# Gated cross-attention with a gated FFN: the selection as transposes into two banks one step later, and the query chunks spread over four steps of the fill

## The chip, the cores and the metric

The kernel runs on one core of one Trainium2 chip. The metric is device time in microseconds (us) of one execution, lower is better. Before the change three runs gave 1384.29 us as the median (1379.42 to 1387.55). Another execution was profiled; its own time was 1379.85 us, with a span of 1378.1 us.

## The reference

```python
x   = x + tanh(g_xattn) * xattn(layernorm(x), ctx)    # x 32x56x256, ctx 32x1500x256
x   = x + tanh(g_ffn)   * ffn(layernorm(x))
xattn: q = x @ Wq.T ; k, v = ctx @ Wk.T, ctx @ Wv.T, interleaved  # 32 heads of 8 channels
       q = rmsnorm(q); k = rmsnorm(k)
       out = softmax(q k^T * 8 ** -0.5) v
ffn:   gating = softmax(x @ W_gate.T); top-1 of 16 heads picks one shared k and v
       y = causal softmax(q k_shared^T / 4) v_shared
```

Everything is float32 at the inputs and the output. Nearly all the work is in the first line: for each of 32 batches, 1500 context rows are projected to keys and values, and 32 heads of 56 queries attend to them.

## The kernel before

The context of a batch is cut into 12 tiles of 125 rows. Two tiles make a pair (`u`), so there are 192 pairs (`NU`), and 12 pairs (a "selection period") belong to two batches, which are one token tile `t` of the 16. Every engine runs its own program, an endless list written out by Python loops over `u`; the engines meet only through semaphores. There is no scheduler: what an engine does is in exactly the order of its loop, and a wait holds up everything behind it on that engine.

A step `u` of the main loop handles several pairs at different stages. TensorE (lines 1160 to 1184) transposes the context of pair `u + 5` into the bank `XC` (`context_transpose`, L1060), projects pair `u + 4` to keys and values in the banks `Y` and `XK` (`project`, L1099), and does the scores of pair `u` (`score`, L1121) and the weighting of pair `u - 1` (`weigh`, L1136). ScalarE (L799 to L824) splits the context into a high part (`cth`, L709), drains the projections (L762, L767) and does the exponentials (L780, L786). VectorE (L986 to L1019) makes the low part of the context (`ctl`, L921), copies and normalises the keys (L926, L930, L938, L951, L956). GpSimd does the root of the keys (L631 to L645) and repeats a part of them (L652). The SyncE queue loads context and transposes keys and queries by DMA.

The weighted sums of two batches pile up in the bank `PV` over 12 steps. Then ScalarE copies them out to `pvs` (`weighted_out`, L795), and TensorE brings them back to one row per query: the selection (`select`, L1144 to L1154), at the end of the step with `u % 12 == 0`. It multiplies each of eight slices of `pvs`, as the loaded operand, by 36 columns of the identity, into the bank `Y`. VectorE copies `Y` to `got` (`end_got`, L962), and the next projection into `Y` waits for that copy (L1168). The reciprocal, the weighting, the residual and the statistics follow, one in each of the next steps. There are 15 selections in the loop and one behind it.

The queries are made in eight chunks of two token tiles. A chunk is: transpose of the rows (L1069), copy (L714), projection (L1081), square and copy out (L737, L738), mean of squares (L891, L893), estimate of the root by Ln and Exp (L718, L722), four GpSimd steps (L656 to L666), normalisation (L899), cast to float16 (L728), low part (L906), repeat on GpSimd (L671), DMA transpose (L584). The first three chunks (`Q_ALONE = 3`) run ahead of the loop. The other five run in its first steps, the fill (`u` from -6), when scores and exponentials have not begun; each chunk uses two neighbouring steps, its normalisation, cast and low part all in the second.

## Time and profile before

| | before |
|---|---|
| median of 3 runs | 1384.29 us |
| lowest, highest | 1379.42, 1387.55 us |
| the profiled execution's own time | 1379.85 us |
| its span | 1378.1 us |
| TensorE busy | 1303.8 us (95%) |
| ScalarE busy | 1150.8 us (84%) |
| VectorE busy | 923.7 us (67%) |
| GpSimd busy | 655.9 us (48%) |

Steps of the loop can be told apart in the trace by the start of the context transposes (L1060), four at a time. Apart from the filling at the start and the FFN behind the loop, the span is a row of 184 such steps. A weight load (PEld) is listed apart from its matmul (PE); where loads and matmuls alternate, the start of one load to the start of the next group's load is what the group costs TensorE, since the end of a matmul overlaps the next.

### The profile page before, as it was taken

Reading aid. Unit: us, or ns where it says so; the run is one execution under the profiler, and the core shown is the slowest. Engines: PE = TensorE matmul, PEld = TensorE weight load, DVE = VectorE, ACT = ScalarE, POOL = GpSimd, SP = SyncE. Lnnn points to the kernel's source line nnn. Section 1 sums busy time; section 2 is a strip of 40 time slices with the busy share of each in tenths; the row PEclk is TensorE's granted clock in tenths of the full one; section 3 lists DMA queues with packets and bytes.
Section 4 is the critical chain, followed back from the end, with each engine's and each line's share of the span. In section 5 each row is a group of like instructions: output and inputs, shape, how many; then the busy total and the mean of one; then the engine's idle time right before and its main releaser. Section 6 shows DMA issues by size and latency. Waiting matters only on the chain.

```text
span 1378.1 us, 61589 instructions
## 1 busy us (share of the span) xinstructions
PE 1303.8 (95%) x26218; PEld 1007.1 (73%) x26218; DVE 923.7 (67%) x1799; ACT 1150.8 (84%) x2388; POOL 655.9 (48%) x1475
## 2 busy tenths in 40 slices
PE   4679999999999999999999999999999999987997
PEld 3457777777777777777777777777777777765775
DVE  7566676766666666666676767676666666653886
ACT  3559899898989898989898989989898989874555
POOL 3354454544544454545454545455444545442443
PEclk9889999999999999999999999999999999998999
DMA  6479667995689677967796779767776788660000
GB/s 145 79 135 136 128 139 136 123 140 126 135 120 143 128 133 120 140 133 135 120 137 126 144 130 132 139 128 137 124 138 129 134 125 141 129 101 1 15 19 25
DMA packets 478891, 163.54 MB, mean 119 GB/s; under 512 B 425227, under 2 KB 478619, under 8 KB 478622
## 3 DMA queue, kind: packets, MB, share of 16 engines
q1 hardware_dynamic: 478622, 159.61, 67.6%
q8 instruction: 211, 3.46, 1.0%
q14 instruction: 58, 0.48, 0.1%
HBM read 52.86 MB, written 1.84 MB: 40 GB/s over the span
## 4 chain that ended last, share of the span: by engine, by line
PE 87%; ACT 5%; issue 3%; DVE 2%; POOL 2%; DMA 1%; SPq 0%; POOLq 0%; ACTq 0%
PE PV L1136 21%; PE Y L1099 20%; PE XK L1099 19%; PE S L1121 9%; PE XC L1060 7%; PE Y L1150 2%; ACT prob L780 2%; PE Y L469 2%; PE PV L515 1%; PE S L489 1%; PE XK L465 1%; PE S L504 1%; DMA gates<-in_g_ffn_dram 1%; ACT v L762 1%; PE S L1081 1%
## 5 line engine op out<-in xcount | busy, mean ns | idle before, releaser
L780 ACT ACTIVATE prob<-S 125x1344 f32<-125x1344 f32 x384 | 498.1, 1297 | 2.2 <-PE S L1121 2.2
L652 POOL COPY kp<-kp 128x1024 f16<-128x1024 f16 x192 | 200.6, 1045 | 310.2 <-DVE kp L956 310.2
L1136 PE MATMUL PV<-prob,v 125*27 125x168 f32 (+1 forms) x9216 | 336.6, 294 | 0.5 <-ACT prob L780 0.5
L1136 PEld LDWEIGHTS PV<-prob,v 125*27 125x27 f32 (+1 forms) x9216 | 259.1, 104 | 37.7 <-ACT prob L780 0.7
L921 DVE TENSOR_TENSOR ctl<-XC,cth 128x512 fp32r<-128x512 f32 x192 | 132.7, 691 | 152.2 <-ACT cth L709 152.2
L1121 PEld LDWEIGHTS S<-q_t,kt 32*128 32x128 f16 x10752 | 113.4, 91 | 130.9 <-issue 129.1
L938 DVE TENSOR_TENSOR khat<-kc,kr 128x512 f32<-128x512 f32 x192 | 152.6, 795 | 29.1 <-POOL kr L645 19.0
L1121 PE MATMUL S<-q_t,kt 32*128 32x56 f16 x10752 | 154.5, 184 | 16.8 <-issue 8.0
L926 DVE COPY kc<-XK 128x256 f32<-128x256 f32 x192 | 81.6, 425 | 128.4 <-ACT ksq L767 128.4
L638 POOL TENSOR_TENSOR kmh<-kme,c_half 128x64 f32<-128x64 f32 x192 | 66.2, 345 | 166.6 <-ACT kr L774 166.6
L1099 PE MATMUL Y<-w_hi,cth 128*128 128x512 f32 x384 | 142.7, 454 | 1.3
L786 ACT ACTIVATE prob<-XK 125x448 f32<-125x448 f32 x192 | 106.0, 552 | 38.1 <-PE XK L1121 22.2
L956 DVE TENSOR_TENSOR kp<-khat,kp 128x512 f16<-128x512 f32 x192 | 133.0, 693 | 6.6
L930 DVE TENSOR_REDUCE kms<-ksq 128x64 f32<-128x512 f32 x192 | 129.8, 676 | 0.0
L1060 PE MATMUL XC<-ident,cx 128*128 128x128 f32 x768 | 126.1, 287 | 3.0 <-DVE ctl L921 2.9
L709 ACT CAST cth<-XC 128x512 fp32r<-128x512 f32 x192 | 114.3, 595 | 13.5 <-PE XC L1060 13.5
L1099 PE MATMUL XK<-w_hi,cth 128*128 128x512 f32 x384 | 123.0, 402 | 0.7 <-DVE kc L926 0.7
L1099 PE MATMUL Y<-w_lo,cth 128*128 128x512 f32 x384 | 123.2, 403 | 0.0
L1099 PE MATMUL Y<-w_hi,ctl 128*128 128x512 f32 x384 | 123.2, 402 | 0.0
L1099 PE MATMUL XK<-w_lo,cth 128*128 128x512 f32 x384 | 121.9, 399 | 0.0
L1099 PE MATMUL XK<-w_hi,ctl 128*128 128x512 f32 x384 | 120.7, 395 | 0.0
L631 POOL TENSOR_TENSOR kme<-kms,c_eps 128x64 f32<-128x64 f32 x192 | 81.5, 425 | 66.6 <-DVE kms L930 64.1
(151 smaller groups left out, 2275.4 us busy)
## 6 DMA issues: line engine op xcount, KB each, us to landing
cx<-in_ctx_dram SPq DMA_DIRECT2D x384, 125.0 KB
kt<-kp SPq DMA_TRANSPOSE x384, 4.0
xs<-in_x_dram SPq DMA_DIRECT2D x4, 448.0 KB
out_dram<-xs SPq DMA_DIRECT2D x32, 56.0 KB
wn_qkv<-in_L_ffn_W_qkv_dram SPq DMA_DIRECT2D x1, 768.0 KB, 11.1
xs<-in_x_dram SPq DMA_DIRECT2D x4, 64.0 KB
wn_q<-in_L_xattn_Wq_dram SPq DMA_DIRECT2D x1, 256.0 KB, 7.6
wn_kv<-in_L_xattn_Wk_dram SPq DMA_DIRECT2D x1, 256.0 KB, 7.2
```

The lines of the kernel that those rows point to most:

```text
L652: nc.gpsimd.tensor_copy(parts[:, :, 2:4], parts[:, :, 0:2]).then_inc(kp_done, 1)
L709: nc.scalar.copy(cth[:, u % C_BUFS], x_pair).then_inc(cth_ready, 1)
L780: nc.scalar.activation(dst, S[0:MT, 0:3, 0:CHUNKS_K * N], ACT.Exp, scale=DH ** -0.5).then_inc(exp_main, 1)
L786: nc.scalar.activation(prob[0:MT, T % P_BUFS, 3 * CHUNKS_K * N:4 * CHUNKS_K * N], fourth(T)[0:MT, 0:CHUNKS_K * N], ACT.Exp, scale=DH ** -0 ...
L921: nc.vector.tensor_tensor(ctl[:, u % C_BUFS], x_pair, cth[:, u % C_BUFS].bitcast(F32), ALU.subtract).then_inc(ctl_ready, 1)
L930: nc.vector.tensor_reduce(kms[:, u % R_BUFS].rearrange("p e h -> p (e h)"), ksq[:].rearrange("p e h d -> p (e h) d"), AX.X, ALU.add).then_ ...
L938: nc.vector.tensor_tensor(khat[:].rearrange("p e h d -> p (e h) d"), kc[:, u % K_BUFS].rearrange("p e h d -> p (e h) d"), kr[:, u % R_BUFS ...
L956: nc.vector.tensor_tensor(parts[:, :, 1], hat, parts[:, :, 0], ALU.subtract).then_inc(lo_done, 1)
L1060: tail = nc.tensor.transpose(x_pair[:, e, c], cx[:, T % CX_BUFS, c * P:c * P + P], ident[:])
L1099: tail = nc.tensor.matmul(kv_banks[e][:], a[:, u % C_BUFS, e, c], w[:, c].rearrange("p e h d -> p (e h d)"), start=(n == 0), stop=(n == le ...
L1121: tail = nc.tensor.matmul((S[:, i] if i < 3 else fourth(T))[:, c * N:(c + 1) * N], kt[rows, T % KT_BUFS, c], q_t[rows, n // 2, c, HALF * ( ...
L1136: tail = nc.tensor.matmul(PV[32 * quad:32 * quad + heads * VW, at * N:(at + heads) * N], v9[0:MT, T % VB, h * VW:(h + heads) * VW], prob[0 ...
```

## The change

Three things are changed.

The selection is eight transposes instead of eight matmuls with 36 columns. A transpose writes 128 columns, so the eight results no longer fit into one bank: four go to `XC` and four to `Y`. The places in the bank are chosen so that what is wanted stands 32 columns apart, nine columns at a time. VectorE copies these out with two copies of 144 elements per partition instead of one of 288.

The selection stands one step later, at the end of the step with `u % 12 == 1`, and the steps that follow it move along by one. VectorE's copies stand behind the normalisation of the keys (`keys_norm`) instead of ahead of the mean of squares. TensorE waits for the first copy ahead of the context transposes, and for the second ahead of the projection.

Only two query chunks run ahead of the loop (`Q_ALONE = 2`), and six run in it. A chunk's work is spread over four steps: rows and projection in the first, mean of squares and root in the second, normalisation and cast in the third, low part, repeat and DMA transpose in the fourth. `q_sb` has four buffers for this, and some FFN tensors now share its memory.

```diff
-SEL_W = 4 * VW
+        sel_banks = ((XC, 0), (Y, VW))
-        q_sb = sb("q_sb", [P, 2, CT * H, DH])
+        q_sb = sb("q_sb", [P, 4, CT * H, DH])
-        Q_ALONE = 3
-        FIRST = Q_ALONE - CHUNKS - 1
+        Q_ALONE = 2
+        FIRST = Q_ALONE - CHUNKS
@@ project2, x_transpose (FFN)
+                if T == 0:
+                    pe.wait_ge(got_done, 2 * PAIRS - 1)
@@ scalar engine, ahead of the loop
-            for c in range(Q_ALONE):
-                rows_out(c)
-                if c > 0:
-                    queries_estimate(c - 1)
-                    queries_hi(c - 1)
-                queries_out(c)
+            rows_out(0)
+            queries_out(0)
+            rows_out(1)
+            queries_estimate(0)
+            queries_out(1)
@@ scalar engine, in the loop
+                if c - 1 > 0 and is_chunk(c - 1):
+                    queries_estimate(c - 1)
                 if is_chunk(c):
                     rows_out(c)
-                if is_chunk(c - 1):
-                    queries_estimate(c - 1)
                 if is_pair(u + AHEAD_P):
                     drain_projection(u + AHEAD_P, 1)
-                if is_chunk(c - 1):
-                    queries_hi(c - 1)
+                if is_chunk(c - 2):
+                    queries_hi(c - 2)
@@ vector engine
             def end_got(t):
-                dve.wait_ge(sel_done, t + 1)
                 if t > 0:
                     dve.wait_ge(att_done, t)
-                nc.vector.tensor_copy(got[:], Y[:, 0:H * VW]).then_inc(got_done, 1)
+                for b, (bank, shift) in enumerate(sel_banks):
+                    dve.wait_ge(sel_done, 2 * t + b + 1)
+                    nc.vector.tensor_copy(sums[:, 16 * b:16 * b + 16],
+                                          bank[:].rearrange("p (h r) -> p h r", r=32)[:, :, shift:shift + VW]
+                                          ).then_inc(got_done, 1)
-                if is_chunk(c - 1):
+                if c - 1 > 0 and is_chunk(c - 1):
                     queries_ms(c - 1)
+                if is_chunk(c - 2):
+                    queries_norm(c - 2)
+                if c + 1 > Q_ALONE and is_chunk(c + 1):
+                    rows_normed(c + 1)
+                if is_chunk(c - 3):
+                    queries_lo(c - 3)
-                if 0 <= t < PAIRS - 1 and late == 0:
-                    end_got(t)
                 if is_pair(u + AHEAD_P):
                     keys_ms(u + AHEAD_P)
                 if is_pair(u + AHEAD_N):
                     keys_norm(u + AHEAD_N)
+                if 0 <= t < PAIRS - 1 and late == 1:
+                    end_got(t)
@@ tensor engine
             def select(t):
                 pe.wait_ge(pvs_ready, 2 * t + 2)
-                pe.wait_ge(y_free, min(TILES * (t + 1) + AHEAD_P + 1, NU))
-                for h in range(HQ):
-                    a = h - max(at for at, _ in SLOTS if at <= h)
-                    tail = nc.tensor.matmul(
-                        Y[:, h * SEL_W:(h + 1) * SEL_W], pvs[:, h].rearrange("p b n -> p (b n)"),
-                        ident[:].rearrange("p (i r) -> p i r", r=32)[:, :, a * VW:a * VW + VW],
-                        start=True, stop=True)
-                tail.then_inc(sel_done, 1)
+                pe.wait_ge(ctl_ready, min(TILES * (t + 1) + AHEAD_T + 2, NU))
+                pe.wait_ge(y_free, min(TILES * (t + 1) + AHEAD_P + 2, NU))
+                for b, (bank, shift) in enumerate(sel_banks):
+                    for n in range(4):
+                        l = 4 * b + n
+                        slot = l - max(at for at, _ in SLOTS if at <= l)
+                        base = n * P + shift - slot * VW
+                        tail = nc.tensor.transpose(bank[:, base:base + P], pvs[:, l].rearrange("p b n -> p (b n)"),
+                                                   ident[:])
+                    tail.then_inc(sel_done, 1)
+                if t >= 0 and u % TILES == 2:
+                    pe.wait_ge(got_done, 2 * t + 1)
                 if is_pair(u + AHEAD_T):
                     context_transpose(u + AHEAD_T)
                 if is_chunk(c):
                     queries_rows(c)
-                if t >= 0 and u % TILES == 1:
-                    pe.wait_ge(got_done, t + 1)
+                if t >= 0 and u % TILES == 2:
+                    pe.wait_ge(got_done, 2 * t + 2)
-                if t >= 0 and u % TILES == 0:
+                if t >= 0 and (u % TILES == 1 or u == NU):
                     select(t)
```

TensorE before, around the first selection. It stands between the last scores of step 12 and the context transposes of step 13.

```order
L1121 MATMUL S<-q_t,kt 128x56 x3
L1121 MATMUL XK<-q_t,kt 128x56
L1150 MATMUL Y<-ident,pvs 128x36 x8
L1060 MATMUL XC<-ident,cx 128x128 x4
L1099 MATMUL Y<-w_hi,cth 128x512 x2
L1099 MATMUL Y<-w_lo,cth 128x512 x2
```

TensorE after the change, at the same selection, now at the end of step 13.

```order
L1125 MATMUL S<-q_t,kt 128x56 x3
L1125 MATMUL XK<-q_t,kt 128x56
L1158 MATMUL XC<-ident,pvs 128x128 x4
L1158 MATMUL Y<-ident,pvs 128x128 x4
L1064 MATMUL XC<-ident,cx 128x128 x4
L1103 MATMUL Y<-w_hi,cth 128x512 x2
```

The place between scores and context transposes is the same, a step later; the next user of `XC` now stands right behind it.

VectorE before, in the step of the selection (`kc` is the copy of the keys, `khat` their normalisation, `kp` their two float16 parts).

```order
L926 COPY kc<-XK 128x256
L962 COPY got<-Y 128x288
L930 TENSOR_REDUCE kms<-ksq 128x64
L938 TENSOR_TENSOR khat<-kc,kr 128x512
L951 CAST kp<-khat 128x64x8
L956 TENSOR_TENSOR kp<-khat,kp 128x64x8
L921 TENSOR_TENSOR ctl<-XC,cth 128x512
L926 COPY kc<-Y 128x256
L966 RECIPROCAL rden<-got 128x32
```

VectorE after, in the step of the selection.

```order
L926 COPY kc<-XK 128x256
L930 TENSOR_REDUCE kms<-ksq 128x64
L938 TENSOR_TENSOR khat<-kc,kr 128x512
L963 COPY got<-XC 128x144
L963 COPY got<-Y 128x144
L951 CAST kp<-khat 128x64x8
L956 TENSOR_TENSOR kp<-khat,kp 128x64x8
L921 TENSOR_TENSOR ctl<-XC,cth 128x512
L926 COPY kc<-Y 128x256
L969 RECIPROCAL rden<-got 128x32
```

The mean of squares and the normalisation of the keys have moved ahead of the copies of the selection.

ScalarE before, one step of the fill with a query chunk (from `queries_rows` of chunk 5 on; `prob` holds the squares here).

```order
L714 COPY xn_t<-S 128x512
L718 ACTIVATE q_ln<-q_ms 128x64
L722 ACTIVATE q_r<-q_ln 128x64
L762 COPY v<-XK 128x32x8
L767 ACTIVATE ksq<-XK 128x256
L728 CAST q<-q_sb 128x64x16
L737 ACTIVATE prob<-S 128x512
L738 COPY q_sb<-S 128x512
L709 CAST cth<-XC 128x512
L762 COPY v<-Y 128x32x8
L767 ACTIVATE ksq<-Y 128x256
```

ScalarE after, the same kind of step.

```order
L722 ACTIVATE q_ln<-q_ms 128x64
L726 ACTIVATE q_r<-q_ln 128x64
L718 COPY xn_t<-S 128x512
L766 COPY v<-XK 128x32x8
L771 ACTIVATE ksq<-XK 128x256
L732 CAST q<-q_sb 128x64x16
L742 ACTIVATE prob<-S 128x512
L743 COPY q_sb<-S 128x512
L713 CAST cth<-XC 128x512
L766 COPY v<-Y 128x32x8
L771 ACTIVATE ksq<-Y 128x256
```

The rows are the same but for the estimate, which stands ahead of the copy of the rows; what the rows do not show is that the cast (L728, now L732) belongs to the chunk before the one it belonged to.

## Rows read from the trace of the kernel before

**Rows 1.** Parts 1 and 2 of the page: TensorE's busy time, granted clock by slice.

```profile
PE 1303.8 (95%) x26218; PEld 1007.1 (73%) x26218; DVE 923.7 (67%) x1799; ACT 1150.8 (84%) x2388; POOL 655.9 (48%) x1475
...
PEclk9889999999999999999999999999999999998999
```

**Rows 2.** Stretches of single steps: start:end length, busy per engine, clock, DMA share.

```profile
153.83:159.61 5.78, 5.78 (x139) 4.48 (x129) 4.01 (x8) 5.44 (x12) 2.90 (x7) 1.00 0.77 153
159.61:167.56 7.95, 7.52 (x155) 6.17 (x145) 2.96 (x6) 7.52 (x15) 2.58 (x6) 1.00 0.71 139
167.56:173.74 6.18, 6.09 (x131) 4.58 (x131) 5.13 (x11) 3.90 (x9) 3.43 (x8) 1.00 0.23 60
...
312.59:320.33 7.74, 7.65 (x132) 5.72 (x131) 5.62 (x11) 3.91 (x9) 3.75 (x8) 0.78 0.38 84
```

**Rows 3.** The timeline around the first selection: start, us, engine, line, idle before.

```profile
165.24 0.56 ACT L795 COPY pvs<-PV 128x448 f32<-128x448 f32 x1
...
165.86 1.86 PEld L1150 LDWEIGHTS Y<-ident,pvs 128*128 128x128 f32 x16 [0.54 <-ACT pvs L795]
...
167.56 0.51 PEld L1060 LDWEIGHTS XC<-ident,cx 128*128 128x128 f32 x4
...
167.87 0.46 DVE L962 COPY got<-Y 128x288 f32<-128x288 f32 x1 [3.65 <-PE Y L1150]
...
168.38 0.30 PEld L1099 LDWEIGHTS Y<-w_hi,cth 128*128 128x128 f32 x2 [0.32 <-DVE got L962]
```

**Rows 4.** The timeline of TensorE in the FFN, eight transposes of 128x128.

```profile
1290.30 1.04 PE L504 MATMUL S<-ident,pr 128*128 128x128 f32 x8
1291.17 0.27 PE L477 MATMUL XC<-ident,ks_rep 128*128 128x128 f32 x1
```

**Rows 5.** Stretches again: the steps of the fill, and the FFN.

```profile
47.30:56.60 9.30, 7.16 (x29) 5.73 (x28) 4.45 (x10) 4.70 (x11) 2.88 (x9) 0.82 0.73 122
56.60:64.06 7.46, 5.91 (x29) 4.50 (x28) 4.80 (x11) 5.10 (x13) 3.18 (x9) 1.00 0.08 27
64.06:76.65 12.59, 8.31 (x29) 6.70 (x28) 7.88 (x15) 5.17 (x13) 6.65 (x16) 0.73 0.56 104
...
82.95:93.97 11.02, 4.61 (x81) 3.29 (x82) 7.69 (x15) 5.93 (x15) 8.15 (x19) 0.91 0.89 127
93.97:101.94 7.97, 7.97 (x129) 6.22 (x130) 4.47 (x8) 5.54 (x11) 3.92 (x9) 0.70 0.91 167
...
1280.00:1340.00 60.00, 60.00 (x715) 43.74 (x713) 52.46 (x119) 34.36 (x101) 28.03 (x37) 1.00 0.06 18
```

**Rows 6.** The chain of waits up to the first exponential: start, us, what.

```profile
22.45 0.60 ACT prob L737
...
29.50 2.62 DVE stats L847 x8
...
32.77 0.70 DVE q_sb L899
...
35.66 0.21 ACT rst L282
...
37.74 1.10 PE S L1069 x4
...
92.13 1.19 ACT prob L780
```

**Rows 7.** The timeline of one fill step with a query chunk.

```profile
58.52 0.66 PE L1069 MATMUL S<-ident,xn 128*128 128x128 f32 x4 [1.30 <-DVE xn L312]
...
61.61 0.57 ACT L714 COPY xn_t<-S 128x512 f32<-128x512 f32 x1
61.65 0.68 DVE L891 TENSOR_REDUCE q_ms<-prob 128x64 f32<-128x512 f32 x1
...
62.23 1.99 PE L1081 MATMUL S<-wq_t,xn_t 128*128 128x256 f32 x8 [0.25 <-ACT xn_t L714]
...
62.87 0.26 ACT L722 ACTIVATE q_r<-q_ln 128x64 f32<-128x64 f32 x1
```

More of the change, by code:

```diff
@@ L129, in gated_attention_kernel @@
         att = sb("att", [P, H, DH])
-        xn2 = sb("xn2", [P, D])
-        xt2 = sb("xt2", [P, IC, P])
+        xn2 = q_sb[:, 2, 0:H].rearrange("p h d -> p (h d)")
+        xt2 = q_sb[:, 2, H:2 * H].rearrange("p (c h) d -> p c (h d)", c=IC)
         qt2 = sb("qt2", [P, 2, 2, P])
@@ L323, in x_out @@
                 act.wait_ge(f_t1, T + 1)
-                nc.scalar.copy(xt2[:], x_ctx).then_inc(f_xt, 1)
+                nc.scalar.copy(xt2, x_ctx).then_inc(f_xt, 1)
             def probs_out(T):
@@ L429, in finish @@
                     dve.wait_ge(f_out, T)
-                nc.vector.tensor_tensor(yo[:], got[:, :, 0:FD], ry[:].rearrange("p (h o) -> p h o", o=1)
+                nc.vector.tensor_tensor(yo, got[:, :, 0:FD], ry[:].rearrange("p (h o) -> p h o", o=1)
                                         .broadcast_to((P, FH, FD)), ALU.mult).then_inc(f_yo, 1)
@@ L458, in project2 @@
                 else:
-                    pe.wait_ge(got_done, PAIRS)
+                    pe.wait_ge(got_done, 2 * PAIRS)
                 for c in range(IC):
@@ L590, in _ @@
                 load(u)
-            for v in range(1 - CHUNKS - 1, NU - AHEAD_N):
+            for v in range(FIRST, NU - AHEAD_N):
+                c = v - FIRST + Q_ALONE
+                if is_chunk(c - 3):
+                    queries_transposed(c - 3)
                 if is_pair(v + AHEAD_N):
                     keys_transposed(v + AHEAD_N)
-                if is_chunk(v + CHUNKS):
-                    queries_transposed(v + CHUNKS)
                 if CX_BUFS // 2 <= v + AHEAD_N + ahead < NU:
@@ L671, in queries_repeat @@
                 nc.gpsimd.tensor_copy(parts[:, :, 3], parts[:, :, 2]).then_inc(q_done, 1)
-            for v in range(-CHUNKS, NU - AHEAD_P + 1):
-                u = v + AHEAD_P
-                if is_chunk(v + CHUNKS):
-                    queries_rsqrt(v + CHUNKS)
+            queries_rsqrt(0)
+            for v in range(FIRST, NU - AHEAD_P + 1):
+                u, c = v + AHEAD_P, v - FIRST + Q_ALONE
+                if is_chunk(c - 3):
+                    queries_repeat(c - 3)
+                if c - 1 > 0 and is_chunk(c - 1):
+                    queries_rsqrt(c - 1)
                 if is_pair(u):
@@ L727, in queries_hi @@
                     act.wait_ge(q_t_ready[c - 2], 32)
-                nc.scalar.copy(q4[:, c % 2, :, 0:2], q_sb[:, c % 2].rearrange("p h (o d) -> p h o d", o=1)
+                nc.scalar.copy(q4[:, c % 2, :, 0:2], q_sb[:, c % 4].rearrange("p h (o d) -> p h o d", o=1)
                                .broadcast_to((P, CT * H, 2, DH))).then_inc(q_hi, 1)
@@ L734, in queries_out @@
                     act.wait_ge(q_red, c - 1)
-                    act.wait_ge(q_lo, c - 1)
+                if c >= 4:
+                    act.wait_ge(q_lo, c - 3)
                 q = S[:, 2 + c % 2].rearrange("p (h d) -> p h d", d=DH)
                 nc.scalar.activation(q_sq[:, c % 2], q, ACT.Square, scale=DH ** -0.5).then_inc(q_sqd, 1)
-                nc.scalar.copy(q_sb[:, c % 2], q).then_inc(q_cp, 1)
+                nc.scalar.copy(q_sb[:, c % 4], q).then_inc(q_cp, 1)
             def ffn_weights_out():
@@ L778, in exps_main @@
                 act.wait_ge(sc_done, T + 1)
+                if T == 0:
+                    act.wait_ge(q_red, CHUNKS)
                 dst = prob[0:MT, T % P_BUFS, 0:3 * CHUNKS_K * N].rearrange("p (a n) -> p a n", a=3)
@@ L987, in _ @@
                 c = u - FIRST + Q_ALONE
-                if is_chunk(c - 1):
+                if c - 1 > 0 and is_chunk(c - 1):
                     queries_ms(c - 1)
+                if is_chunk(c - 2):
+                    queries_norm(c - 2)
+                if c + 1 > Q_ALONE and is_chunk(c + 1):
+                    rows_normed(c + 1)
+                if is_chunk(c - 3):
+                    queries_lo(c - 3)
                 t, late = u // TILES - 1, u % TILES
@@ L1011, in _ @@
                 if 0 <= t < PAIRS - 1:
-                    if late == 0:
+                    if late == 1:
                         end_reciprocal(t)
-                    if late == 1:
+                    if late == 2:
                         end_weighted(t)
-                    if late == 2:
+                    if late == 3:
                         end_add(t)
-                    if late == 3:
+                    if late == 4:
                         end_stats(t)
```

29 lines of the change are left out of this document (8 added, 21 removed).

## The prediction

> **What bounds the kernel now.** I read the page first. TensorE is busy for 95% of the span and its clock is granted nearly throughout, except in the first slices [rows 1]. So outside the start and the end the kernel is as long as what stands in TensorE's queue, and a microsecond taken out of that queue is a microsecond of the span. Then I cut the loop into its steps. An ordinary step takes 5.78 us and TensorE has no gap in it; ScalarE is busy for 5.44 us of it and is the next bound, 0.34 us behind [rows 2]. A step with a selection takes 7.95 us and the step behind it 6.18. That repeats 15 times: in all of them the first is 7.95 to 7.98 and, in 12 of them, the second is 6.18 to 6.24. In the other three (the one shown, and steps of 7.64 and 7.68 us elsewhere) the second step took about 7.7, at a granted clock of 0.78 instead of 1.00 [rows 2]. Last I read the fill. There TensorE has gaps (4.61 us busy of 11.02), and the step lengths go up and down between 7.5 and 12.6 us with the clock between 0.70 and 1.00 [rows 5]. The first exponential stands at 92.13 us [rows 6]; the steady row of steps begins some 10 us after it. So the change touches two places with different limits: the selection, where TensorE's own work and two short waits count, and the fill, where a chain through all engines counts.
>
> **The selection.** Before, it costs a step's excess of 7.95 - 5.78 = 2.17 us and 6.18 - 5.78 = 0.40 in the next, 2.57 us together. The timeline divides this: the wait for `pvs` (0.54 us on the weight loads), 16 loads from 165.86 to 167.56, that is 1.70 us or 0.106 each, and 0.32 us in which the projection waits for `got` [rows 3]; the rest is the restart behind the waits. The 36-column matmul is no cheaper than this because each call is two passes, and each pass pays for its load.
>
> After, eight transposes are issued, one pass each. The same shape stands in the FFN: eight of them take 1290.30 to 1291.17, 0.87 us [rows 4]. The wait for `pvs` goes, since the copy is a whole step old. Is a new wait late instead? The first four transposes have left TensorE 0.44 us after the start and have landed 0.17 later (a matmul group of eight runs to 1.04 where the next starts at 0.87 [rows 4]). The copy of 144 elements isn't in the trace; it costs between 0.23 (half of 0.46, the copy of 288 [rows 3]) and 0.46 us. I take 0.31, since part of such a copy is fixed. Then XC is free at 0.44 + 0.17 + 0.31 + 0.05 (the step from `got`'s end to the load, 168.33 to 168.38 [rows 3]) = 0.97 us, 0.10 after TensorE is ready. Y is free at 1.04 + 0.31 + 0.05 = 1.40, and TensorE reaches it at 0.97 + about 0.4 (the context transposes to the projection). So a selection costs about 1.0 us. With two full copies of 0.46 it is 1.6; with no wait at all 0.87.
>
> Is VectorE there in time? Before, it sat idle for 3.65 us ahead of `got` [rows 3]. After, it waits for the first half only, which comes 0.43 (the `pvs` restart) and 1.1 us (the whole against the first half) sooner from where the queue stands, and two operations of about 0.68 us go ahead of the wait. 3.65 - 0.43 - 1.1 - 1.36 leaves some 0.7 us. Behind the copies stand the two halves of `kp` and then `ctl`, of which TensorE needs `ctl` only a step later. The next term is ScalarE: the copy to `pvs` (0.56 us [rows 3]) used to stand in a step of 7.95 us and now stands in one of 5.78, with 5.44 + 0.56 = 6.0 us of work. It can push TensorE by up to 0.2 us; a longer step follows in which ScalarE catches up. I count nothing for it in the sum and 3 us (15 x 0.2) in the range.
>
> Gain: (2.57 - 1.0) x 15 = 23.5 us. From 2.57 - 1.6 to 2.57 - 0.87 it would be 14.5 to 25.5. The 16th selection, behind the loop, is covered by other waits of the FFN's start; I count nothing.
>
> **The clock behind the selection.** Before, three of 15 selections were followed by a step at 0.78, 7.74 instead of 6.18 us, or 1.5 us each [rows 2]. Ahead of these steps TensorE had waited 0.54 us, run loads with 36 columns for 1.70, done the context transposes and waited again, 2.9 us from 165.5 to 168.38 without one wide matmul [rows 3]. After, this stretch is 1.4 us with hardly a gap. I expect no fall: gain 4.5 us, bounds 0 and 4.5.
>
> The page TensorE: Matmul & The Clock Gate of the Trainium skill (Part 4: PE-mode transpose) speaks against this: the full clock isn't held up by transposes, which it says do not count as busy in the same way. If it applied, each of the 15 selections could drop the clock, and that is a rival below. The trace leans against it: the FFN has at least 8 transposes among its work per tile and the granted clock was 1.00 over 60 us [rows 4, 5].
>
> **The fill.** *Its start.* Before, the loop's first rows are transposed at 37.74 us. VectorE had two normalisations, two low parts and a second mean of squares ahead of it. After, the squares of chunk 0 are ready at 23.05 (22.45 + 0.60 [rows 6]); the mean of squares (about 0.9) and one pair of rows (about 0.7) bring VectorE to 24.7, the statistics take 2.62 to 27.3, the aggregation 0.65 (from 32.12 to 32.77) and the first estimate 0.25 to 28.2, then from the second one (35.66) to TensorE's restart (37.74) 2.1 us [rows 6]. With some 0.4 us of handing over that is 30.7, 7 us sooner, but with one chunk less behind it.
>
> *Its steps.* In the new order the normalisation, GpSimd's four steps, the cast and the low part no longer stand between a chunk's squares and the next rows. What stays is a ring: projection of chunk c on TensorE, squares and copy out, next context transposes, rows and first key projection, drain, key copy, mean of squares of chunk c, estimate, copy of the next rows, and the projection of chunk c + 1, which is ahead of it in no queue. From the rows' start to the mean of squares 61.65 - 58.52 = 3.13 us; to the estimate's end 63.13 - 61.65 = 1.48; copy of the rows 0.57; projection 1.99 [rows 7]; context transposes 0.5 (the row with x4 [rows 3]); semaphores about 0.15. Sum 7.8 us per step. Before, the two steps at 0.82 and 0.73 clock took 9.30 and 12.59, the one between 7.46 [rows 5].
>
> *Its end.* Two steps without key projections: rows, copy and slow projection from 30.7 to about 36.3, then one ring without projections, about 6.7, to 43.0. Four rings of 7.8 us end at 74.2. From there the key projection, drain, mean and estimate, drain and cast (3.0 + 1.5 + 0.65 + 1.05) lead to the first exponential at about 80.5, against 92.13 before: 11.6 us. The steps now have gaps of about 2 us on TensorE. A step at the low clock costs 7.97 - 5.78 = 2.2 us [rows 5, 2]; I put one such step more into the new fill than I have in my sum, and take 9.5 us. The bounds: with all four rings at the low clock 11.6 - 8.8 = 2.8; with none 11.6. The last casts and low parts now stand in steps 0 to 2, beside exponentials. ScalarE gets one more cast, 1.05 us; TensorE has 3.4 us of weighting there before it needs the next exponential, so this is hidden. The DMA transposes of the queries come later too, in steps in which the queues were busy for 0.89 and 0.91 of the time [rows 5]; keys are transposed three steps ahead, which is the cover, and if it fails some 3 us are lost.
>
> **The sum.** 23.5 + 4.5 + 9.5 = 37.5 us. From the profiled execution's own time, 1379.85, that gives 1342.3. The median of the runs is 4.4 us above that execution; I don't know how much of this is clock falls that would go. I forecast **1344 us**.
>
> **The rivals.** (a) *The fill keeps its length.* The ring runs at the low clock, since each step leaves TensorE idle for 2 us. For it: before, three of the five steps shown were below 1.00. Against: the step at 1.00 had gaps of the same size (5.91 busy of 7.46) [rows 5]. The fill gives about 3 us: 1351. (b) *Transposes let the clock fall at every selection.* The price is 1.5 us x 15 = 22.5: 1344 + 22.5 = 1366. Against it are [rows 4, 5]. (c) *The selection doesn't get cheaper by as much as it says.* ScalarE pushes the step of `pvs` and the copies cost 0.46 each: 0.6 + 0.2 more per selection, 12 us less: 1356. (d) *Slower.* TensorE now waits for VectorE ahead of the context transposes, and VectorE waits for GpSimd's root ahead of its copies. If VectorE comes late by a whole idle stretch, 3.65 us, the context, its low part and the next projection all start late: 15 x 3.65 = 55 us, 1344 + 55 = 1399. It decides from 37.5 / 15 = 2.5 us late per selection on. Against it: about 0.7 us to spare, and VectorE busy for only 4.01 us of a step [rows 2].
>
> **How the numbers follow.** The forecast has 0.66 (its own range 1337 to 1350), (a) 0.16, (b) 0.07, (c) 0.07, (d) 0.04. The range 1334 to 1358 holds the forecast with its bounds, (a) and (c), and leaves out (b) and (d). A measurement of this kernel tells about 0.5% (7 us) from no change. The forecast, (a), (b) and (c) are all faster by more than that: 0.94 with a little taken off for what I don't see; slower 0.04; same 0.02.
>
> **What would show it.** Steps with a selection (now `u % 12 == 1`) of 6.7 to 6.9 us, the step ahead of them at 5.8 to 5.9 and the one behind at 5.8; no wait of TensorE for `pvs`; eight loads of 0.87 us; a copy of `got` near 0.31 us; no clock of 0.78 behind a selection. In the fill: the loop's first rows near 31 us, steps of 7 to 8.5 us, the first exponential at 80 to 84 us. It is wrong if TensorE waits for `got` by more than 0.3 us per selection, if the first exponential stands above 89 us, or if clock falls follow most selections.

## The result: 1343 us, 2.9% faster, and the profile after

| | before | after |
|---|---|---|
| median of 4 runs each, side by side | 1383.26 us | 1343.18 us |
| lowest, highest | 1379.42, 1387.55 | 1340.88, 1344.26 |
| ratio, 95% interval | | 0.9707 (0.9675 to 0.9739) |
| the profiled execution's own time | 1379.85 us | 1344.26 us |
| its span | 1378.1 us | 1342.5 us |

The forecast was 1344 us, with a range of 1334 to 1358. The first thing to read on the page is again TensorE's row, with the row of its clock: the answer to [rows 1].

```profile
PE 1280.6 (95%) x26090; PEld 985.9 (73%) x26090; DVE 925.5 (69%) x1815; ACT 1149.8 (86%) x2388; POOL 660.8 (49%) x1475
...
PEclk9989999999999999999999999999999999997999
```

TensorE is busy for 23.2 us less and its share is still 95%, so nothing else took over as the bound. The span is 35.6 us shorter; the other 12.4 us are time in which TensorE stood idle, in the fill and ahead of the selections.

I then cut the span at the same places in both traces: the context transposes that open step 2, and the last ones, which open step 186. Step 2 is the first of the steady row.

| part of the span | before | after | gain |
|---|---|---|---|
| up to step 2 (the fill) | 101.86 | 91.43 | 10.4 |
| step 2 to step 186 (the loop) | 1113.88 | 1089.37 | 24.5 |
| behind that (the last steps and the FFN) | 162.3 | 161.7 | 0.7 |

**The loop.** The stretches of single steps after the change answer to [rows 2]. Columns: start:end, length, busy time of TensorE, its weight loads, VectorE, ScalarE and GpSimd, clock, DMA share, GB/s.

```profile
149.85:155.63 5.78, 5.78 (x140) 4.48 (x129) 4.01 (x8) 5.44 (x13) 2.90 (x7) 1.00 0.69 138
155.63:162.46 6.83, 6.83 (x147) 5.33 (x136) 4.66 (x9) 6.65 (x15) 2.86 (x7) 1.00 0.72 139
162.46:168.25 5.79, 5.79 (x129) 4.50 (x128) 4.19 (x9) 4.64 (x10) 3.04 (x7) 1.00 0.67 133
```

The step in which `pvs` is copied (the first row) takes 5.78 us, as an ordinary one. The step with the selection has a median of 6.905 us over the 15 of them (6.84 to 7.1), and the one behind it a median of 5.76 (5.75 to 5.91), always at the full clock, so it costs nothing over an ordinary 5.78. So a selection costs 1.13 us instead of 2.57, which is 21.6 us over 15. The three low-clock steps behind selections are gone, another 4.5 us. The 154 other steps of the loop take 8.6 us more than 154 x 5.78; before it was 6.9. 21.6 + 4.5 - 1.7 makes 24.4 of the 24.5 us of the table.

The timeline around the first selection answers to [rows 3] (start, us, engine, line, operation, idle before and what ended it).

```profile
161.12 0.80 DVE L938 TENSOR_TENSOR khat<-kc,kr 128x512 f32<-128x512 f32 x1 [0.27 <-POOL kr L648]
...
161.41 0.42 PEld L1158 LDWEIGHTS XC<-ident,pvs 128*128 128x128 f32 x4
...
161.79 0.47 PEld L1158 LDWEIGHTS Y<-ident,pvs 128*128 128x128 f32 x4
...
162.10 0.31 DVE L963 COPY got<-XC 128x144 f32<-128x144 f32 x1 [0.18 <-PE XC L1158]
162.46 0.42 PEld L1064 LDWEIGHTS XC<-ident,cx 128*128 128x128 f32 x4 [0.20 <-DVE got L963]
...
162.54 0.31 DVE L963 COPY got<-Y 128x144 f32<-128x144 f32 x1
...
162.90 0.30 PEld L1103 LDWEIGHTS Y<-w_hi,cth 128*128 128x128 f32 x2
```

The eight loads have no wait ahead of them and end at 162.26, 0.85 us after they began. VectorE stands ready 0.18 us before the first half has landed. TensorE then waits 0.20 us for the copy of `XC`, and not at all for the one of `Y`, which ends at 162.85, just before the projection starts. Over all 15 selections the two idle times are these (us, times): the first is VectorE's ahead of `got`, the second TensorE's.

```profile
  PE XC L1158: 4.5, 15
who waited for it (us, times):
  PEld XC L1064: 4.0, 15
```

That is 0.30 us to spare for VectorE and a wait of 0.27 us for TensorE per selection. The loads' 0.85 and the 0.27 make 1.12, which is all that a selection costs (1.13).

**The fill.** The chain of waits (start, us, what) answers to [rows 6].

```profile
23.34 2.62 DVE stats L853 x8
...
29.05 0.95 PE S L1073 x4
...
71.69 1.23 SPq L586
...
72.96 6.79 DMA q_t<-q
...
80.77 1.29 ACT prob L786
```

The loop's first rows stand at 29.05 us (before 37.74), and the first exponential at 80.77 (before 92.13). (`L586` is the issue of a DMA transpose of queries, `q_t<-q` its landing.) The rows of ScalarE and the stretches of the fill show how it gets there and what holds it up at the end; the stretches answer to [rows 5].

```profile
33.81:41.13 7.32, 4.78 (x18) 3.74 (x16) 3.32 (x7) 3.50 (x7) 1.47 (x5) 0.73 0.13 37
41.13:49.35 8.22, 6.54 (x30) 5.27 (x29) 4.63 (x10) 4.70 (x11) 1.45 (x4) 0.89 0.44 96
49.35:56.73 7.38, 5.70 (x30) 4.53 (x29) 4.68 (x11) 5.10 (x13) 4.78 (x13) 1.00 0.49 106
56.73:64.11 7.38, 5.70 (x30) 4.53 (x29) 6.51 (x14) 5.10 (x13) 6.75 (x14) 1.00 0.74 135
71.48:82.65 11.17, 4.44 (x83) 3.36 (x81) 7.72 (x14) 6.35 (x14) 9.92 (x20) 0.90 1.16 153
82.65:91.43 8.78, 7.83 (x135) 6.16 (x128) 4.67 (x8) 6.46 (x12) 3.60 (x7) 0.74 0.66 147
```

```profile
76.42 0.39 ACT L771 ACTIVATE ksq<-XK 128x256 f32<-128x256 f32 x1
79.82 1.04 ACT L732 CAST q<-q_sb 128x1024 f16<-128x1024 f32 x1 [3.02 <-DMA q_t<-q]
80.77 1.28 ACT L786 ACTIVATE prob<-S 125x1344 f32<-125x1344 f32 x1
```

The first step has no key projections yet. Each of the next four is one turn of the ring through the engines that the prediction describes. Of these four rings, the first is at a clock of 0.89 and takes 8.22 us, the other three (two of them shown) take 7.38 us each, at the full clock and with gaps on TensorE of 1.7 us. Then step 0 takes 11.17 us. ScalarE's cast of a late chunk needs one of the two buffers of `q`, and this becomes free only when the DMA transposes of an earlier chunk have landed; they are issued at 71.69 us, and the second of them lands 6.79 us after its own issue, in a stretch with a DMA share of 1.16. The first exponential stands behind that cast on ScalarE, so 3.02 us pass idle. Step 1 then runs at a clock of 0.74 and takes 8.78 us.

How much of the 10.4 us is the change and how much the single trace can be read from the other kernels below. Of the kernels with this fill, seven in all with this one, step 2 begins at 89.3 to 92.5 us; with the old fill it begins at 101.86 in one trace and 99.88 in the other. So the fill gives between 7.3 and 12.6 us.

### The profile page after: what moved, and what is told of

Its sections match the earlier page's. It is cut to its first block, busy times and chain, and to the rows that moved or that the text cites. A ratio compares the mean times of both kernels' runs of the same rounds, so it can differ in the third digit from the quotient of the medians.

```text
span 1342.5 us, 61351 instructions
## 1 busy us (share of the span) xinstructions
PE 1280.6 (95%) x26090; PEld 985.9 (73%) x26090; DVE 925.5 (69%) x1815; ACT 1149.8 (86%) x2388; POOL 660.8 (49%) x1475
## 4 chain that ended last, share of the span: by engine, by line
PE 91%; issue 3%; ACT 2%; POOL 1%; SPq 1%; DMA 1%; DVE 1%; POOLq 0%; ACTq 0%
PE PV L1140 24%; PE Y L1103 20%; PE XK L1103 20%; PE S L1125 10%; PE XC L1064 8%; PE Y L471 2%; PE PV L517 1%; PE S L491 1%; PE XK L467 1%; PE S L1085 1%; PE S L506 1%; PE XC L1158 1%; DMA gates<-in_g_ffn_dram 1%; PE XK L1125 1%; DMA q_t<-q 1%
## 5 line engine op out<-in xcount | busy, mean ns | idle before, releaser
L792 ACT ACTIVATE prob<-S 125x448 f32<-125x448 f32 x192 | 107.8, 562 | 0.0
```

The costliest lines, as they stand in the source:

```text
L792: nc.scalar.activation(prob[0:MT, T % P_BUFS, 3 * CHUNKS_K * N:4 * CHUNKS_K * N], fourth(T)[0:MT, 0:CHUNKS_K * N], ACT.Exp, scale=DH ** -0 ...
```

## The experiments

The numbers of lines are those of each kernel's own trace. The lengths of the step with the selection and of the step behind it are medians over the 15 selections. The kernels of one group ran on one chip and share the runs of the kernel before: 1382.69 us for the first four, 1381.3 for the next four, 1385.37 for the last three.

### The selection alone, and the fill alone

The first kernel is the one before with the new selection only (all of `select`, `end_got` and the waits from the diff), and the old fill. The second is the changed kernel with the old selection put back.

```diff
@@ selection alone, against before
-                if t >= 0 and u % TILES == 0:
+                if t >= 0 and (u % TILES == 1 or u == NU):
                     select(t)
@@ fill alone, against the changed kernel
-                if t >= 0 and (u % TILES == 1 or u == NU):
+                if t >= 0 and u % TILES == 0:
                     select(t)
```

> The kernel before with the new selection alone (eight transposes into two banks, one step later); the fill is that of before. My theory: the two parts are independent, the selection gives 21.6 us (15 x 1.44) and the three clock falls behind selections are gone (4.5 us), so about 1357 us, 26 us under before; selection step 6.9 us, the next 5.8, no step behind a selection above 7.2 us; the first exponential stays at 92 us. Rival (the parts share their gain, since the fill's length sets which phase the clock and the DMA queues are in): less than 20 us here, and steps behind selections that fall to 0.78 again.

> The changed kernel with the selection of before (36-column matmuls into Y, at the end of step u % 12 == 0). My theory: the fill gives what it gave in the changed kernel, the start of step 2 at 91.4 us instead of 101.9, so about 1373 us, 10 us under before; selection steps of 7.95 us and some clock falls behind them. Rival: the gain at the start is given back in the steps behind it (the last casts and low parts stand among the exponentials): step 2 at 91.4 but less than 7 us at the end.

The selection alone gave 1351.19 us (1348.26 to 1352.57), ratio 0.9771 (0.9754 to 0.9787): 31.5 us. Its steps are 6.905 and 5.78 us, no low clock. The fill alone gave 1371.87 (1367.29 to 1376.17), ratio 0.9920 (0.9896 to 0.9945): 10.8 us. Its steps are 7.95 and 6.18 us as before, and three of its steps behind a selection took 7.47 to 7.73 us. So the two parts are separate: each has its own effect in its own place. Their sum, 42.3 us, stands beside 40.1 for both. The 31.5 are 6 us more than I expected; in the trace the span is 28.6 us shorter, of which the loop gives 28.4 (21.6 and 4.5, and 2.3 in the other steps). Its fill, which is the old one, was 2.0 us shorter than before and its stretch behind the loop 1.8 us longer: so much differs between two traces of nearly the same code in these places. In the trace of the fill alone step 2 begins 10.1 us sooner, and 3.4 of this are lost again behind the loop, where that trace has the longest stretch of all (165.8 us).

### Transposes without the move, the move without transposes

The first kernel has the transposes in the step of the copy to `pvs`, where the matmuls stood before:

```diff
@@ tensor engine
-                if t >= 0 and (u % TILES == 1 or u == NU):
+                if t >= 0 and u % TILES == 0:
                     select(t)
```

> The changed kernel with its selection (transposes, two banks) moved back to the end of step u % 12 == 0. It tells the instructions from the place. My theory: the wait for pvs comes back (0.45 us on the matmuls), nothing else changes much: selection step 7.3 us, 1350 us, some 7 us above the changed kernel (15 x 0.45). Rival (the place hardly matters because the wait for pvs overlaps the wait for got): within 2 us of the changed kernel.

The second has the selection one step later, but with the old matmuls into one bank and the one old copy:

```diff
-                        tail = nc.tensor.transpose(bank[:, base:base + P], pvs[:, l].rearrange("p b n -> p (b n)"),
-                                                   ident[:])
+                    tail = nc.tensor.matmul(
+                        Y[:, h * SEL_W:(h + 1) * SEL_W], pvs[:, h].rearrange("p b n -> p (b n)"),
+                        ident[:].rearrange("p (i r) -> p i r", r=32)[:, :, a * VW:a * VW + VW],
+                        start=True, stop=True)
```

> The changed kernel with the 36-column matmuls of before (one bank, one copy), but one step later, where pvs has long been ready. My theory: 1.70 us of matmuls and a wait for the one copy of about 0.45 us: selection step and the next one together 2.2 us over two ordinary steps, against 1.13 for the transposes: 1359 us, 16 us above the changed kernel. On the clock: if the idle wait for pvs brought the falls to 0.78, there is none here; if the narrow matmuls themselves did, 2 to 4 of the 15 steps behind a selection are again about 7.6 us and the time is 3 to 6 us more.

Stretches of the step with a selection and the one behind it, of the first kernel:

```profile
148.23:155.53 7.30, 6.87 (x147) 5.33 (x136) 4.69 (x9) 6.99 (x15) 2.89 (x7) 1.00 0.74 139
155.53:161.34 5.81, 5.80 (x129) 4.51 (x129) 4.20 (x9) 4.45 (x10) 3.05 (x7) 1.00 0.54 123
```

and of the second:

```profile
156.14:163.62 7.48, 7.48 (x155) 6.18 (x145) 4.34 (x8) 7.30 (x15) 2.85 (x7) 1.00 0.75 150
163.62:169.80 6.18, 6.09 (x131) 4.59 (x130) 4.34 (x9) 4.10 (x10) 3.04 (x7) 1.00 0.44 100
```

In the first, TensorE is busy for 0.43 us less than the step is long: the wait for `pvs`. In the second there is no such gap, but 155 matmuls instead of 147. The medians of the two steps are 7.376 + 5.757 for the first kernel, which is 1.57 us over two ordinary steps, and 7.479 + 6.191 for the second, 2.11 us over them. Beside the 2.57 of before, the transposes alone save 1.00 us per selection and the move alone 0.46; together that is 1.46, and the changed kernel saves 1.44. The times: 1346.55 us (1343.93 to 1349.49), ratio 0.9740 (0.9719 to 0.9761), and 1360.19 us (1353.53 to 1361.27), ratio 0.9828 (0.9802 to 0.9855). Two thirds of the selection's gain are the single pass and the copy that begins after half of it, one third is the wait that a step's distance hides. The single pass and the copy in halves were not tried apart; the loads alone went from 1.70 to 0.85 us. The time of the first kernel is only 3.4 us above that of the changed one, where 7 were expected. By the two traces its selections cost 6.4 us more, as expected, but its fill was 2.2 us shorter (step 2 at 89.25 us), the other steps of its loop took 3.8 us less and the stretch behind the loop 0.8.

### Do transposes let the clock fall? Four times as many, and twice the narrow matmuls

```diff
@@ against the changed kernel: 32 transposes instead of 8
-                    for n in range(4):
+                    for n in 4 * list(range(4)):
@@ against the kernel with the old matmuls one step later: 16 of them, 32 passes
-                for h in range(HQ):
+                for h in 2 * list(range(HQ)):
```

> The changed kernel with each of the eight transposes of a selection issued four times over (32 instead of 8, same result), 3.4 us of transposes and then the four context transposes, without a wide matmul in between. It tells whether transposes hold up the granted clock. Theory 1 (they do): selection step 6.9 + 2.55 = 9.45 us, every step behind it 5.8, no fall: 1343 + 38 = 1381 us. Theory 2 (they do not, as the notes say): the clock falls behind most of the 15 selections, each costing some 1.5 to 2.2 us more: 1403 to 1414 us.

> The selection with 36-column matmuls one step later, the eight matmuls issued twice over (32 passes, 3.4 us, as long as the 32 transposes of the other kernel, but with 36 columns instead of 128 in each). It tells whether it is the few columns of these matmuls that let the clock fall. Theory 1 (they do): the clock falls behind most of the 15 selections, 1.5 to 2.2 us each, against few with the 32 transposes. Theory 2 (falls come from idle waits alone): none, selection and next step together 2 x 5.78 + 3.9 us.

The two make TensorE do about 3.4 us of selection work in the same place. First the 32 transposes, the step and the one behind it:

```profile
154.10:163.32 9.22, 9.22 (x170) 7.92 (x160) 4.70 (x9) 7.50 (x15) 2.86 (x7) 1.00 0.76 140
163.32:169.36 6.04, 6.04 (x131) 4.56 (x129) 4.19 (x9) 3.91 (x9) 3.06 (x7) 1.00 0.41 88
```

Then the 32 passes with 36 columns:

```profile
155.73:165.00 9.27, 9.27 (x171) 7.97 (x161) 4.34 (x8) 7.50 (x15) 2.85 (x7) 1.00 0.68 136
165.00:172.66 7.66, 7.57 (x131) 5.70 (x131) 4.34 (x9) 3.90 (x9) 3.04 (x7) 0.78 0.44 92
```

The steps with the selection are alike to 0.05 us, and the counts of matmuls to one. The steps behind them are not: 6.02 to 6.05 us behind each of the 15 with transposes, and 7.1 to 8.3 us behind 12 of the 15 with narrow matmuls (6.2 behind the other three). Behind the first selection TensorE waits for `got` in both kernels, 0.20 us in the first and 0.32 in the second. The clock doesn't need this wait to fall, since two of the 12 falls come ahead of it, while the narrow matmuls still run. One of them (their loads run from 459.50 to 463.58 us here; the clock is the third number from the end):

```profile
461.00:462.64 1.64, 1.64 (x17) 1.64 (x17) 0.00 (x0) 0.40 (x1) 0.00 (x0) 1.00 0.53 152
462.64:463.20 0.56, 0.56 (x5) 0.56 (x4) 0.00 (x0) 0.00 (x0) 0.00 (x0) 0.50 0.33 110
```

The mean clocks of the two spans are 0.991 and 0.969. The times are 1375.84 us (1371.68 to 1379.09, ratio 0.9969, 0.9954 to 0.9983) and 1399.34 (two runs, 1397.99 and 1400.69, ratio 1.0145, 1.0116 to 1.0173). So of two kinds of work of the same length, the clock falls with the narrow one and not with the transposes. By the page TensorE: Matmul & The Clock Gate of the Trainium skill (Part 4: PE-mode transpose) the full clock does not engage for transposes; this trace does not bear that out, with a clock of 1.00 in and behind 3.4 us of them, 15 times out of 15. How it would be without the wide matmuls around them no run here shows.

The other traces agree. Behind the old selection in its old place the clock fell 6 times of 30 (3 in the kernel before, 3 with the fill alone), behind the old matmuls one step later in 0 of 15, and behind transposes in none of 135 selections in nine traces. What stays open is whether the narrow matmuls do it by their width or by their being two passes each; they were not tried apart.

### Starting early without spreading

Two chunks run ahead of the loop, but a chunk's work stands in two steps, as before.

```diff
-        q_sb = sb("q_sb", [P, 4, CT * H, DH])
+        q_sb = sb("q_sb", [P, 2, CT * H, DH])
@@ vector engine: norm, next rows and low part behind the keys, all in the second step
+                if is_chunk(c - 1):
+                    queries_norm(c - 1)
+                if is_chunk(c + 1):
+                    rows_normed(c + 1)
+                if is_chunk(c - 1):
+                    queries_lo(c - 1)
```

> The changed kernel with two chunks ahead of the loop, but each chunk of the loop done in two neighbouring steps as before (normalisation, cast, low part and repeat right behind the mean of squares). It tells what of the 10.4 us of the fill is the earlier start and what the spreading. My theory: the steps are bound by the chain through GpSimd as before (7.5 to 12.6 us with a chunk and key projections, four of them instead of three): the loop starts some 4 us sooner than before, but one more such step stands in it, so the first exponential is at 92 to 98 us, and the time 1355 to 1361. Rival (the start is what gives): first exponential below 86 us, time below 1349.

1354.99 us (1350.37 to 1358.3), ratio 0.9821 (0.9789 to 0.9854). The first exponential stands at 97.5 us and step 2 begins at 107.2, which is 15.8 us later than in the changed kernel. The steps of the fill take 9.30, 7.77, 12.25, 11.74 and 15.92 us. So `Q_ALONE = 2` alone makes the fill longer than before (step 2 at 101.86, and at 99.88 with the new selection); what shortens it is the spreading over four steps.

### The late casts behind the exponentials

In the steps in which pairs are already scored, ScalarE casts behind its exponentials instead of ahead of them.

```diff
-                if is_chunk(c - 2):
+                if is_chunk(c - 2) and not is_pair(u):
                     queries_hi(c - 2)
@@ behind the exponentials of the step
+                if is_chunk(c - 2) and is_pair(u):
+                    queries_hi(c - 2)
```

> The changed kernel with the float16 cast of chunks 6 and 7 (steps 0 and 1) behind that step's exponentials and context copy on ScalarE, instead of ahead of them. In the changed kernel the first exponential, 80.8 us, waits for a cast that itself waits 3.0 us for the DMA transpose of chunk 4. My theory: without it the first exponential starts at about 76.9 us and nothing else is late, 4 us at step 2, 1339 us. Rival (the keys' DMA transposes or TensorE's low clock take over): step 2 starts less than 1.5 us sooner.

1337.71 us (1336.5 to 1341.59), ratio to the kernel before 0.9703 (0.9681 to 0.9724). The first exponential, and the stretches of steps 0 and 1:

```profile
76.12 1.29 ACT L786 ACTIVATE prob<-S 125x1344 f32<-125x1344 f32 x1
```

```profile
70.92:77.83 6.91, 4.26 (x82) 3.22 (x81) 6.31 (x12) 5.28 (x13) 6.44 (x14) 1.00 0.99 131
77.83:84.28 6.45, 5.75 (x139) 4.46 (x128) 4.63 (x9) 6.26 (x13) 5.32 (x11) 1.00 1.08 186
```

6.91 and 6.45 us stand where the changed kernel has 11.17 and 8.78. With the wait for the DMA gone the low clock of step 1 is gone too, and step 2 begins 7.15 us sooner. Step 2 itself takes 6.66 us instead of 5.76, so 0.9 of it is given back at once.

### The mean of squares ahead of the key copy, and both again on one chip

The last three kernels ran side by side: the one just shown with a further change, itself, and the changed kernel. The further change puts VectorE's mean of squares of the chunk ahead of the second key copy.

```diff
-                if c - 1 > 0 and is_chunk(c - 1):
+                if u == FIRST:
                     queries_ms(c - 1)
@@ behind the copy of keys_out(u + AHEAD_P, 1), ahead of keys_out(u + 1 + AHEAD_P, 0)
+                if is_chunk(c):
+                    queries_ms(c)
```

> The version with the late casts of chunks 6 and 7 (1337.71 us), and in the fill VectorE's mean of squares of the chunk now stands ahead of its copy of the second half of the keys, right behind the projection that it needs. Theory 1: the fill is a ring through all engines (rows, copy, projection, squares, mean, estimate, copy of the next rows), so taking a key copy (about 0.4 us) and what stands around it out of it shortens each of about five steps by 0.4 to 0.8 us: step length 6.6 to 7.0 us instead of 7.38, first exponential at 73 to 74.5 us instead of 76.12, time 1334 to 1336 us. Rival: an engine's own work bounds the step (VectorE is busy for about 7.0 us of it, or TensorE at a lower clock), then the key copy only comes later, the drain of the next projection waits for it, and the first exponential stands within 1 us of 76.12; time 1337 to 1339.

> The same kernel as the one with the casts of chunks 6 and 7 behind the exponentials of steps 0 and 1, run again beside the changed kernel on one chip. If the 5.5 us between 1337.71 and 1343.18 are the kernel's own (first exponential at 76.12 instead of 80.77, and no low clock in step 1), they come again: 4 to 7 us below the changed kernel. Rival: they were the chip's or the batch's, and the two are within 2 us.

> The changed kernel itself, to compare the two others with on one chip: 1341 to 1345 us, first exponential at 80 to 82 us, ring of the fill at 7.4 us.

| kernel | median | lowest, highest | ratio to before | first exponential | step 2 | step 186 | rest |
|---|---|---|---|---|---|---|---|
| changed kernel | 1340.72 | 1338.15, 1343.48 | 0.9683 (0.9654 to 0.9712) | 81.51 | 92.54 | 1180.88 | 157.7 |
| late casts | 1339.37 | 1334.1, 1340.55 | 0.9668 (0.9638 to 0.9698) | 77.40 | 85.57 | 1175.81 | 162.9 |
| and mean first | 1335.56 | 1332.63, 1337.19 | 0.9647 (0.9619 to 0.9675) | 73.62 | 82.62 | 1170.81 | 160.0 |

The late casts gave 1.4 us here, not the 4 to 7 expected. The fill did get shorter again: step 2 began 7.0 us sooner, and step 186 5.1 us sooner. But in the profiled executions the stretch behind step 186 took 157.7 us in one and 162.9 in the other. Over all traces of this study it takes 156.1 to 165.8 us, whatever was changed in the fill. Part of this goes with the clock: its mean over that stretch is 0.93 in the changed kernel and 0.90 with the late casts, and it is 0.98 in the trace with 156.1 us and 0.89 in the one with 165.8. What decides how often it falls there is open. That is a spread larger than the gain, and the gain of the late casts is shown for the fill only, not for the whole time.

With the mean first as well, the highest of five runs (1337.19) lies below the lowest of six of the changed kernel (1338.15): 5.2 us by the medians. This is the fastest version by its median; against the late casts alone it is 3.8 us lower, but the runs of the two overlap. Two of its steps in the fill tell what bounds it now.

```profile
47.42:53.78 6.36, 5.67 (x29) 4.51 (x28) 4.94 (x12) 5.00 (x13) 4.36 (x11) 1.00 0.54 114
53.78:61.41 7.63, 5.67 (x30) 4.53 (x29) 6.95 (x14) 5.22 (x13) 7.15 (x15) 1.00 0.58 115
```

```profile
57.06 0.32 POOL L669 TENSOR_TENSOR q_root<-q_n,q_r 128x64 f32<-128x64 f32 x1
57.34 0.32 POOL L634 TENSOR_TENSOR kme<-kms,c_eps 128x64 f32<-128x64 f32 x1
57.48 0.69 DVE L899 TENSOR_REDUCE q_ms<-prob 128x64 f32<-128x512 f32 x1 [0.49 <-POOL q_root L669]
```

As long as GpSimd is busy for only 4.36 us, the ring turns in 6.36 us: theory 1. In the next step, the first with the repeat of the keys (`kp`, 1.04 us) on it, it is busy for 7.15 us, the step is 7.63 us long, and VectorE waits 0.49 us for `q_root` ahead of the mean: the rival, with GpSimd as the engine. The five steps from 40.92 to 75.33 us average 6.9 us, and the first exponential stands at 73.62; both lie where theory 1 put them (6.6 to 7.0, and 73 to 74.5), but in the steps with the repeat it is the rival that sets the length.

Three buffers of `q` instead of two would perhaps take away the wait of the cast as well; that was not tried.

## Why the prediction was right

The sum was 37.5 us, and between the two traces it is 35.6: 21.6 for the selections, 4.5 for the clock, 10.4 for the fill and 0.7 behind the loop, less 1.7 in the other steps. The medians are 40.1 us apart.

**The selection (forecast 23.5 us, measured 21.6).** The mechanism holds in each of its steps: one pass per transpose and eight loads of 0.85 us (0.87 expected), no wait for `pvs`, copies of 0.31 us (0.31), no wait for `Y`. The term that was mis-sized is the wait for `XC`: I put 0.10 us and it is 0.27 on average and 0.20 in the first. From the loads' start to the copy are 0.69 us (161.41 to 162.10) where I had 0.61, and TensorE was ready at 0.85 instead of 0.87. So XC is free at 1.05 instead of 0.97, and the context transposes are late by 0.20 there; in the other selections it is a little more. (1.13 - 1.0) x 15 are the 1.9 us that are missing. The prediction named more than 0.3 us of this wait as a sign that it is wrong, so 0.27 came close to it.

**VectorE is there in time.** I expected 0.7 us to spare and it is 0.30. The rival in which TensorE waits for VectorE needed 2.5 us per selection; it was not close, but half of the margin I had worked out did not exist, since `khat` now waits 0.27 us for GpSimd's root, just ahead of the copies.

**The copy to `pvs` in an ordinary step** costs nothing: the median is 5.78 us. The working put the copy's 0.56 us into this step, and that was wrong. At the first selection the copy begins at 155.51 us, 0.12 us before the step ends (0.12 to 0.13 in 11 of the 15), so ScalarE is busy for 5.44 us in this step as in any other and carries the copy into the longer one behind it. The 3 us that I held in the range for it were not needed.

**The clock (forecast 4.5, measured 4.5).** No step behind a selection was at the low clock. The reason given was that the stretch without a wide matmul shrinks from 2.9 to 1.4 us and loses its gaps. Its length is refuted as the cause: with 32 transposes this stretch is over 3.4 us long, longer than before the change, and the clock did not fall once. As far as these two kernels tell, it is the kind of work in it that counts. I also counted the waits as part of the cause. The kernel with 16 narrow matmuls had no wait for `pvs`, only the one for `got`, and fell 12 times of 15, twice before that wait. The one with eight of them and no wait for `pvs` fell not once in its trace, against three times before; whether the wait helps the fall or that is chance, one trace of each cannot say.

**The fill (forecast 9.5, measured 10.4).** The sum came out well partly by luck, because errors cancelled, and because single traces with this fill differ by some 3 us (step 2 at 89.3 to 92.5 us). Its start was 1.65 us earlier than forecast (29.05 against 30.7). A ring at the full clock took 7.38 us and not 7.8, and four of them, the first at 0.89, ended at 71.48 instead of 74.2 us. From there the first exponential should have been 6.3 us away; it was 9.3. What I missed is the cast's wait for its buffer, 3.02 us. I had priced the late DMA transposes at "some 3 us" if their cover failed, but for the keys in the steps behind, and the queries' own buffers I had not looked at. So the gain at the first exponential is 11.4 us, where I had 11.6 before the clock. Of this the way on to step 2 gave back 1.0, with one step at the low clock as in the sum (8.78 us); there I had put 2.2 for one more step at the low clock, but the kernel before had such a step in the same place (7.97 us at 0.70 [rows 5]), so it was not one more.

**The rivals.** (a) is refuted by the stretches of the ring, three of four at 1.00 and 7.38 us although TensorE has gaps of 1.7 us in each. (b) is refuted by the 15 steps at 1.00 behind the selections and by the 32 transposes. (c) did not come: the step of `pvs` is not pushed and the copies cost 0.31. (d) did not come: TensorE waits 0.27 us and not the 2.5 that it needed. The ordinary steps, 154 of the loop's 184, which the sum left alone, took 3.2 to 8.9 us more than 154 x 5.78 in the kernels of this study, mostly in rows of up to eight steps at 5.9 to 6.0 us; what makes these is open.

## What to carry to other kernels

Where a small result is brought into another layout by matmuls with the identity, a transpose of the full width cost half of a narrow float32 matmul here (0.106 against 0.21 us) although it writes 3.6 times as many columns, because it is one pass instead of two; and a consumer that copied the first half while the second was made left a wait of only 0.27 us. A step's distance between a copy and the matmuls that load it hid a wait of 0.46 us at no cost. When a chunk's work is spread over more steps, follow the buffers of each of its stages, down to the DMA that frees them: here the only new wait was a cast that waited for a DMA transpose of two chunks earlier, and the next engine in the ring, GpSimd, was busy for 6.75 of its 7.38 us.

## What the runs showed of the hardware that was not expected

- A DMA transpose of the queries landed 6.79 us after its issue in a stretch with a DMA share of 1.16; the median of all 16 of them in that trace is 3.9 us.
- The low clock of a step in the fill went with one wait, but not by it alone: behind a step in which TensorE was busy for 4.44 of 11.17 us the next ran at 0.74; with the wait gone (4.26 of 6.91 us busy) it ran at 1.00, in both profiles of that kernel. With the step 6.91 us long as well, but the mean moved, it ran at 0.77, so the gap is not the whole condition.
- Nearly the same code behind the loop took 156.1 to 165.8 us in 13 traces, with mean clocks of 0.98 and 0.89 at the two ends.
